# A graph network's middle passes: node rows grouped by 32 features, five transposes for four node blocks, quarter-array products

### What does this kernel compute?

```python
x = _layernorm(x + layer(x, ...), axis=-1)

def _fctp_scalar_attr(x0, x1, z, Ws, Wv):        # x0: 64 scalars, x1: 32 vectors
    s = x0 @ Ws * z / np.sqrt(Ws.shape[0])
    v = jnp.einsum('nuc,uw->nwc', x1, Wv) * z[:, :, None] / np.sqrt(Wv.shape[0])
    return (s, v)
s0, s1 = _fctp_scalar_attr(x0, x1, z, W_sc0, W_sc1)   # self term, stays with the node
h0, h1 = _fctp_scalar_attr(x0, x1, z, W_l1_0, W_l1_1) # table that the edges gather from
```

### What was edited?

The normalized rows `xn` lie by groups of 32 features: for each group the four blocks of nodes stand side by side, 4 x 32 = 128 columns. One transpose of such a group gives 32 features of all four blocks, in four row groups of the array, so that five transposes cover what took eight. Each product then has 32 rows, one row group: two accumulating ones for the 64 scalars, and one for each vector component, for each of four blocks, in the order of the block pairs (0, 2) and (1, 3). The weights are laid out anew to fit. The square root (`deviation`) of a quad is taken one step later on ScalarE, and ahead of the copy of the transposed blocks.

```diff
-        xn = sb("xn", [P, RING, 4, D])
+        xn = sb("xn", [P, RING, SEGS, 4, NV])
         xta = sb("xta", [P, 2, 4 * P])
-        xtb = sb("xtb", [P, 2, 4 * P])
+        xtb = sb("xtb", [P, 2, P])
...
+        weight = w[f"node{after + 1}"]
+        segments = lambda ap: ap.rearrange("p (s k) -> p s k", s=SEGS)
+        turn_of = {0: 1, 2: 2, 1: 3, 3: 4}
...
                 for t in (2, 3):
-                    act.wait_ge(o_ready, 4 * q + t + 1)
+                    act.wait_ge(o_ready, 4 * q + turn_of[t])
...
                 nc.scalar.copy(xta[:, c % 2, :], p_ta[c % 2][:, :])
-                nc.scalar.copy(xtb[:, c % 2, :], p_tb[c % 2][:, :]).then_inc(t_copied, 1)
+                nc.scalar.copy(xtb[:, c % 2, :], p_tb[c % 2][:, 0:P]).then_inc(t_copied, 1)
...
             def step(i, c):
                 messages(quad(i, c - 2))
+                deviation(quad(i, c + 1))
                 copy_t(quad(i, c))
                 normalize_high(quad(i, c + 1))
-                deviation(quad(i, c + 2))
...
                 for t in (0, 1):
-                    last = nc.vector.tensor_scalar(xn[:, c, t, :], src[:, c, t, :], mean[:, c, t, 0:1], rstd[:, c, t:t + 1],
+                    last = nc.vector.tensor_scalar(xn[:, c, :, t, :], segments(src[:, c, t, :]), mean[:, c, t, 0:1], rstd[:, c, t:t + 1],
                                                    ALU.subtract, ALU.mult)
...
-                for t in range(4):
-                    nc.tensor.transpose(p_ta[c % 2][:, t * P:(t + 1) * P], xn[:, c, t, 0:P], w["ident"][:, :])
-                    last = nc.tensor.transpose(p_tb[c % 2][:, t * P:(t + 1) * P], xn[:, c, t, D - P:D], w["ident"][:, :])
+                for s in range(SEGS):
+                    part = xn[:, c, s, :, :].rearrange("p t k -> p (t k)")
+                    out = p_ta[c % 2][:, s * P:(s + 1) * P] if s < 4 else p_tb[c % 2][:, 0:P]
+                    last = nc.tensor.transpose(out, part, w["ident"][:, :])
                 last.then_inc(t_ready, 1)
...
                 pe.wait_ge(t_copied, q + 1)
-                for t in range(4):
-                    if t < 2:
-                        need(pe, table_low, 2 * (q - 1) + t + 1)
+                for s, t in [(s, t) for pair in ((0, 2), (1, 3)) for s in range(SEGS) for t in pair]:
+                    rows = slice(t * NV, (t + 1) * NV)
+                    o = p_o[t][:, 0:2 * D].rearrange("p (k c) -> p k c", k=2)
+                    if s == 0:
+                        if t < 2:
+                            need(pe, table_low, 2 * (q - 1) + t + 1)
+                        else:
+                            need(pe, self_high, 2 * (q - 1) + t - 1)
+                    if s < 2:
+                        nc.tensor.matmul(o[:, :, 0:NS], xta[rows, c % 2, s * P:(s + 1) * P], weight[rows, s * P:(s + 1) * P],
+                                         start=(s == 0), stop=(s == 1))
                     else:
-                        need(pe, self_high, 2 * (q - 1) + t - 1)
-                    o = p_o[t][:, 0:2 * D].rearrange("p (k c) -> p k c", k=2)
-                    nc.tensor.matmul(o[:, :, 0:P], xta[:, c % 2, t * P:(t + 1) * P], wa[:, :], start=True, stop=True)
-                    nc.tensor.matmul(o[:, :, P:D], xtb[:, c % 2, t * P:(t + 1) * P], wb[:, :], start=True, stop=True).then_inc(o_ready, 1)
+                        xt = xta[rows, c % 2, s * P:(s + 1) * P] if s < 4 else xtb[rows, c % 2, :]
+                        last = nc.tensor.matmul(o[:, :, s * NV:(s + 1) * NV], xt, weight[rows, 2 * P:2 * P + NS], start=True, stop=True)
+                    if s == SEGS - 1:
+                        last.then_inc(o_ready, 1)
```

More of the change, by code:

```diff
@@ L996, in middle_pass @@
         z_of = lambda q, t: w["z_node"][:, bass.ds(4 * q + t, 1)]
-        wa, wb = w[f"node{after + 1}_a"], w[f"node{after + 1}_b"]
+        weight = w[f"node{after + 1}"]
+        segments = lambda ap: ap.rearrange("p (s k) -> p s k", s=SEGS)
+        turn_of = {0: 1, 2: 2, 1: 3, 3: 4}
         def wait_stored(eng, i, c):
@@ L1068, in normalize_high @@
                 for t in (2, 3):
-                    last = nc.scalar.activation(xn[:, c, t, :], src[:, c, t, :], ACT.Identity, scale=rstd[:, c, t:t + 1],
+                    last = nc.scalar.activation(xn[:, c, :, t, :], segments(src[:, c, t, :]), ACT.Identity, scale=rstd[:, c, t:t + 1],
                                                 bias=shift[:, c, t:t + 1])
@@ L1096, in self_term @@
                 for t in (0, 1):
-                    dve.wait_ge(o_ready, 4 * q + t + 1)
-                    nc.vector.scalar_tensor_tensor(bout[:, c % 2, t, :], p_o[t][:, 0:D], z_of(q, t), xn[:, c, t, :],
+                    dve.wait_ge(o_ready, 4 * q + turn_of[t])
+                    nc.vector.scalar_tensor_tensor(segments(bout[:, c % 2, t, :]), segments(p_o[t][:, 0:D]), z_of(q, t), xn[:, c, :, t, :],
                                                    ALU.mult, ALU.add).then_inc(self_low, 1)
@@ L1350 @@
         (f"c{_l}_out", (P - NV, P), (_ow, 3 * _ow), _c["factor"]),
[L1351 to L1356, removed]
+        (f"node{_l}", (0, P), (0, NS), _c["self_factor"] / math.sqrt(NS)),
+        (f"node{_l}", (0, P), (NS, P), 1 / math.sqrt(NS)),
+        (f"node{_l}", (0, P), (P, P + NS), _c["self_factor"] / math.sqrt(NS)),
+        (f"node{_l}", (0, P), (P + NS, 2 * P), 1 / math.sqrt(NS)),
+        (f"node{_l}", (0, P), (2 * P, 2 * P + NV), _c["self_factor"] / math.sqrt(NV)),
+        (f"node{_l}", (0, P), (2 * P + NV, 2 * P + NS), 1 / math.sqrt(NV)),
     ]
@@ L1391 @@
            + [f"c{l}_{m}" for l in (1, 2, 3) for m in ("fc1", "fc2", "out")]
-           + [f"node{l}_{m}" for l in (1, 2, 3) for m in ("a", "b")])
+           + [f"node{l}" for l in (1, 2, 3)])
 def lay_out(inputs):
@@ L1459, in lay_out @@
         d[f"c{l}_out"] = out.reshape(P, 3 * ow)
[L1460 to L1468, removed]
+        d[f"node{l}"] = np.tile(np.concatenate([sc0[:NV], l10[:NV], sc0[NV:], l10[NV:], sc1, l11], axis=1), (4, 1))
     return {k: np.ascontiguousarray(v) for k, v in d.items()}
```

### Where does the old version spend its time?

How to read it: one execution, slowest core, us unless ns; L and a number is a source line. 1 busy time by engine, 2 the same in 40 slices (tenths; PEclk the granted TensorE clock), 3 DMA queues, 4 the chain that set the end, 5 groups by cost and what they waited for, 6 DMA issues and landing times. The chain is left out here.

```text
span 7598.5 us, 170019 instructions
## 1 busy us (share of the span) xinstructions
PE 6354.2 (84%) x41862; PEld 5335.9 (70%) x41862; DVE 5151.5 (68%) x18665; ACT 3590.8 (47%) x10102; POOL 4630.2 (61%) x3930
## 2 busy tenths in 40 slices
PE   8899999999979888888879888888889888888800
PEld 7788888888868666666678667777678667767600
DVE  4699999999968666666668544444478544444478
ACT  2577777777768322222268422222268322222255
POOL 2466656566522588888832588888822578888811
PEclk9999999999989889998889899989999888888955
DMA  8433333333367444444467544444467444444477
GB/s 260 137 67 75 71 70 71 72 71 70 72 192 253 115 71 73 72 72 73 72 183 256 126 74 75 75 74 75 73 200 256 109 73 75 73 75 74 72 250 263
DMA packets 693121, 866.71 MB, mean 114 GB/s; under 512 B 241146, under 2 KB 481502, under 8 KB 693046
## 3 DMA queue, kind: packets, MB, share of 16 engines
q0 software_dynamic: 363776, 514.66, 34.5%
q1 hardware_dynamic: 328982, 350.86, 16.1%
q10 hardware_dynamic: 288, 0.33, 0.0%
HBM read 446.67 MB, written 418.76 MB: 114 GB/s over the span
## 5 line engine op out<-in xcount | busy, mean ns | idle before, releaser
L770 PE MATMUL c_p_z<-s_c_same_b,s_c_mid 128*128 128x256 f32 x3528 | 1316.5, 460 | 324.7 <-DVE s_c_mid L734 321.9
L623 POOL DMA_INDIRECT base<-s_c_out,s_c_slot x784 | 1288.6, 1644 | 279.1 <-issue 236.6
L651 ACT COPY s_c_zt<-c_p_z 128x768 f32<-128x768 f32 x588 | 469.5, 799 | 2013.3 <-PE c_p_z L771 2013.3
L612 POOL DMA_INDIRECT s_c_rows<-table,s_c_from_index x1176 | 1183.2, 1006 | 386.7 <-issue 354.1
L289 POOL DMA_INDIRECT base<-a_out,a_slot x392 | 647.1, 1651 | 632.9 <-PE a_p_xd L471 453.7
L783 PE MATMUL c_p_out<-w_c_out,s_c_zt 128*128 128x160 f32 (+3 forms) x7056 | 1003.0, 295 | 2.3 <-ACT s_c_out L662 1.7
L770 PEld LDWEIGHTS c_p_z<-s_c_same_b,s_c_mid 128*128 128x128 f32 x3528 | 630.4, 223 | 492.9 <-DVE s_c_mid L734 448.7
L783 PEld LDWEIGHTS c_p_out<-w_c_out,s_c_zt 128*128 128x128 f32 x7056 | 965.6, 204 | 2.9 <-ACT s_c_out L662 2.0
L334 ACT ACTIVATE a_prod<-a_tb,a_attr 128x160 f32<-128x160 f32 x3136 | 936.6, 417 | 17.4 <-PE a_tb L456 17.3
L771 PEld LDWEIGHTS c_p_z<-s_c_same_a,s_c_mid 128*128 128x128 f32 x3528 | 798.1, 226 | 146.4
L1188 PE MATMUL n_p_o<-w_node_a,s_n_xta 128*128 128x256 f32 x2352 | 781.4, 414 | 43.5 <-ACT s_n_tout L1050 33.7
(11 more groups left out here) (146 smaller groups left out, 15395.3 us busy)
## 6 DMA issues: line engine op xcount, KB each, us to landing
s_n_src<-base SPq DMA_DIRECT2D x392, 320.0 KB, 3.2
base<-s_n_bout POOLq DMA_DIRECT2D x294, 320.0 KB, 2.5
table<-s_n_tout POOLq DMA_DIRECT2D x294, 320.0 KB, 3.3
s_c_target_row<-dst_row SPq DMA_DIRECT2D x294, 256.0 KB, 3.1
acc<-w_zeros SPq DMA_DIRECT2D x49, 648.0 KB, 3.4
s_n_agg<-acc SPq DMA_DIRECT2D x98, 324.0 KB, 3.6
f_src<-x_segments SPq DMA_DIRECT2D x98, 320.0 KB, 4.1
base<-f_bout POOLq DMA_DIRECT2D x98, 320.0 KB, 4.0
```

The source lines that it names most:

```text
L612: pool.indirect_dma_start(rows[:, j, t, :], None, table, bass.IndirectOffsetOnAxis(ap=from_index[:, c, 2 * r + t:2 * r + t + 1], axis=0)). ...
L623: pool.indirect_dma_start(acc, bass.IndirectOffsetOnAxis(ap=slot[:, j % 4, t:t + 1], axis=0), out[:, j % 2, t, :], None, compute_op=ALU.ad ...
L651: nc.scalar.copy(zt[:, j % 2, :, :].rearrange("p k e -> p (k e)"), p_z[j % 2][:, 0:6 * P]).then_inc(z_copied, 1)
L770: nc.tensor.matmul(z, mid[:, s, 1, k, :], same_b[:, s, :], start=True, stop=False)
```

### How long did it take before?

| | before |
|---|---|
| time, median of 3 runs | 7598.29 us (7595.4 to 7599.62) |
| profiled execution | 7600.09 us, span 7598.5 us |
| PE busy | 6354.2 us (84%), 41862 instructions |
| PE weight loads busy | 5335.9 us (70%) |
| DVE busy | 5151.5 us (68%), 18665 instructions |
| ACT busy | 3590.8 us (47%), 10102 instructions |
| POOL busy | 4630.2 us (61%) |
| DMA moved | 866.71 MB, mean 114 GB/s |

### What was expected?

The prediction took DVE to bound the middle passes: 3.36 us, some 0.1 of gaps and a 0.1 to 0.2 us wait, about 3.67 us a step. Saving 0.18 us over 294 steps, 53 us, gave 7545 us, range 7495 to 7588.

### Did it help?

The kernel now needs 4.1% more time.

| | before | after |
|---|---|---|
| time, median of 6 runs | 7598.35 us (7594.51 to 7604.64) | 7907.4 us (7906.23 to 7909.88) |
| ratio | | 1.0407 (95% interval 1.0393 to 1.042) |
| profiled span | 7598.5 us | 7904.6 us |
| step of a middle pass, 300 us of the first | 3.85 us | 4.92 us |
| granted clock there | 1.00 | 0.50 |

The changed kernel is 4% slower, 309 us. A step is counted as before: 244 statistics calls in 300 us are 61 steps, 4.92 us each. That is 1.07 us more, and 294 times 1.07 us is 315 us: the middle passes hold the whole loss.

The account below looks back on a forecast made before the run.

Parts of the forecast that it names:

- The step that failed: Middle passes: PE work falls from 3.68 to about 3 us a step, so PE no longer holds up other engines.
- the ring of waits between the engines: Middle passes: no engine full; DVE waits 0.37 us a step for ACT, ACT 0.49 for DVE, PE 0.39 for ACT.
- that price: Middle passes: 40 quarter-array products at 45 to 65 ns each with two row groups, 1.8 to 2.6 us a step.
- The named way to a slower kernel: Middle passes: small products wait about 100 ns each for weight loads; PE 4.7 us a step, near 7850 us; slower: chance 0.10.
- The ring of DVE and ACT: Middle passes: DVE's 3.36 us, some 0.1 of gaps and a 0.1 to 0.2 us wait make a step about 3.67 us.
- a new wait for the deviation: Middle passes: DVE's factors need the same step's deviation, ready after 1.48 us against 1.3 to 1.4; 0.1 to 0.2 us.
- The old wait for the means: Middle passes: ACT's deviation waits 0.49 us a step for DVE's means; claimed removed, as they finish a step earlier.
- The second transposed copy: Middle passes: three quarters of this copy removed, from 0.62 us to about 0.3 us as a 128-column copy.

### Why was the prediction wrong?

**The main cause.** The change replaced full-array products by quarter-array ones, forty instructions a step in place of sixteen. TensorE's granted clock stayed at 0.50 (1.2 GHz) in all three middle passes, where it had been 1.00, and at that clock the quarter-array products, two row groups at a time, take 3.68 us a step, with the transposes 4.94 us. TensorE so became the bound: steps of 4.92 us in place of 3.85 us, 294 times (three passes of 98). With two full-array matmuls added to each step of the changed kernel the clock was 1.00 and the time 7609.2 us; with none it was 0.50 and 7907.4 us. The other way round, with the clock still at 0.50 but the products going over four row groups in turn, one run took 7598.1 us. The loss needs both the half clock and the pairing.

**The step that failed.** The forecast said that TensorE would fall from 3.68 to about 3 us of work a step, and so no longer take part in the ring of waits between the engines that sets the step. It took the clock of the kernel before (1.00 in that stretch) as given and priced the products as 45 to 65 ns each, from those of the first pass, 39 ns each. At clock 1.00 that price holds: with 32 full-array matmuls run once ahead of each pass, which raised the clock, the first forty products took 1.99 us, 50 ns each; some microseconds later the clock fell. The first pass, from which the price came, is at 1.00 with products of 32 rows (100 to 200 us), so the row that was read gave no sign. But the clock was no constant of the middle pass; it hung on the very work that was being replaced. The Trainium skill (TensorE: Matmul & The Clock Gate, Part 1) says that sustained activity releases the array's throttle and that its busy state is 2.4 GHz. The trace of the changed kernel differs from that if busy records are taken for activity: 300.00 us busy of 300, at 0.50. No run here isolates what it is in these products that leaves the clock low.

**The named way to a slower kernel.** It said that the small products would wait for their weight loads at about 100 ns each, TensorE would need 4.7 us a step, and the time end near 7850 us. The numbers came close (92 ns, 4.9 us, 7907 us), and so did half of the reason: it had the two row groups, and said nothing of the clock. At clock 1.00 the same pairs, weight loads and all, take 50 ns, so that its price is not that of two row groups alone; that it met the measured one is luck in part. At clock 0.50 the number of groups counts as it said: a row group got a product of 128 columns every 255 ns, with two groups in turn as with four. The forecast gave slower a chance of 0.10 only.

**The ring of DVE and ACT.** This step failed as well. The forecast was a step of 3.67 us: 3.36 us of DVE work, 0.1 of gaps, 0.1 to 0.2 of a new wait for the deviation (the square root, on ACT). These terms add up to 3.56 to 3.66 us, so the 3.67 us stands just above its own sum. With the clock at 1.00 by two full-array matmuls added to each step it was 3.88 us: 3.53 us of work, 0.24 us of that wait (18.3 us over 77 steps), the rest gaps. The wait was under-sized by about 0.1 us, and one term was missing: DVE's normalization got slower by its new layout, 435 against 361 ns an instruction, 0.15 us a step. So even at the full clock the change gained nothing: 7609.2 us against 7595.0 us for the kernel before. The two added matmuls left TensorE idle time (283 of 300 us busy), and none of DVE's waits was for TensorE, but no run had the changed kernel at clock 1.00 throughout without added work. A page bears on the slower normalization: the Trainium skill (VectorE: DVE Perf Modes, What auto-detection actually checks) says that a one-source operation within SBUF gives two results a cycle if the outermost dimensions of source and destination are both even, or equal. The destination is now five groups of 32. The kernel writes the source as five groups, too, which would be equal; only if the source, which lies in one piece, counts as one row of 160 does the rule take the rate away. Whether the 74 ns more are that loss is not shown: no run here tried another grouping.

**What was right.** The old wait for the means vanished (38.6 us in 300 before, 0.0 after), and the kernel before with only the deviation moved took 7564.5 us against 7590.6 us, with a step of 3.75 us. The second transposed copy, shortened from 512 to 128 columns, took 272 ns, as estimated (about 0.3 us). Both are hidden behind TensorE in the changed kernel.

### What carries over to other kernels?

Before full-array matmuls are replaced by matmuls of few rows, treat TensorE's clock as an outcome and not as a given: price the new stream at both levels, and see whether the kernel stands the lower one. If small matmuls have to run, let all four row groups alternate; at the half clock that order took 7598.1 us here and pairs took 7907.4 us. And when a layout is changed to help one engine, price every other engine's instruction that writes it, for its elements may be the same and its time not.

### What did the runs show of the hardware that was not expected?

- A stream of 32-row matmuls that kept TensorE busy by its records for whole passes ran at clock 0.50. Where 32 full-array matmuls had raised the clock to 1.00 ahead of the pass, it was back at 0.50 about 9 us after their end (6.3 of these 8.9 us were busy).
- Forty 32-row products of 160 columns with five transposes every 2.27 us, four row groups in turn, ran at clock 1.00 in the first pass (100 to 200 us), which began at that clock.
- One full-array 128 x 256 fp32 product a step left the clock at 0.50 (8184.1 us), two raised it to 1.00 (7609.2 us): added work made the kernel faster by about 300 us.
- At clock 0.50 the forty products took 3.68 us in pairs of row groups, and in the order of four row groups at most 2.66 us. In both orders a row group got a product of 32 rows and 128 columns every 255 ns; at clock 1.00, in pairs, every 138 ns.
- VectorE's subtract-and-multiply of 128 x 160 fp32 took 361 ns with a plain destination and 435 ns with one in five strided groups. Its self terms, which read the same layout, did not get slower (364 and 382 ns before, 363 and 375 ns with two full-array matmuls added a step), and ScalarE's normalization to the same layout did not get slower (551 ns before, 522 ns after).
